# Stage A of a transformer block: prob's transposes and the scores behind the second qkv block, prefetch hints on the loops, the projection ahead of k's transposes

### What does this kernel compute?

```python
h = _ln(x, ln1_g, ln1_b) + (silu(t) @ W_ada.T + b_ada)
qkv = (h @ Wqkv.T).reshape(b, n, 3, H, HD)              # H, HD = 16, 64
q = _ln(qkv[:, :, 0].transpose(0, 2, 1, 3), qn_g, qn_b)
k = _ln(qkv[:, :, 1].transpose(0, 2, 1, 3), kn_g, kn_b)
v = qkv[:, :, 2].transpose(0, 2, 1, 3)
attn = softmax(einsum('bhnd,bhmd->bhnm', q, k) / sqrt(HD))
o = einsum('bhnm,bhmd->bhnd', attn, v).transpose(0, 2, 1, 3).reshape(b, n, H * HD)
x = x + o @ Wout.T
tok = x.reshape(-1, d)
gate = softmax(tok @ Wgate.T)                           # 8 experts
vals, idx = top_k(gate.T, bs // E)
y = gelu(_ln(tok[idx]) @ fc1 + b1s) @ fc2 + b2s         # per expert
tok = tok.at[idx].add(y * vals)
```

### Which lines change?

The loops of stage A are made with a hint at their back edge. On TensorE the transposes of prob move from behind the third qkv block to right behind the second one, ahead of the scores, and the scores' waits move to the last of those transposes; the projection moves ahead of k's transposes. ScalarE places the transposed probabilities ahead of the exponentials, and its gate copy ahead of the squares. VectorE's reductions, raw copies and sums of probabilities change places.

```diff
--- before.py
+++ after.py
@@ -214,7 +214,7 @@
         def over_tiles(eng, step):
             for i in range(PEEL):
                 step(i, i % UNROLL)
-            with eng.Fori(PEEL // UNROLL, (NT - AHEAD) // UNROLL) as j:
+            with nc.Fori(PEEL // UNROLL, (NT - AHEAD) // UNROLL, engines=(eng.engine,), hint_back_edge=True) as j:
                 for u in range(UNROLL):
                     step(j * UNROLL + u, u)
             for i in range(NT - AHEAD, NT + LAST_SKEW):
@@ -511,21 +511,21 @@
                     low_weights(NQK)
                     low_weights(NQK + 1)
                 copy_raw(1)
+                reduce(0)
                 subtract_max(0)
                 subtract_max(1)
-                reduce(0)
-                reduce(1)
                 copy_raw(2)
                 t = i - 6
                 if live(t):
                     dve.wait_ge(gate_full, t + 1)
                     need(dve, gexp_done, t)
                     nc.vector.tensor_reduce(g_max[:], logit, AX.X, ALU.max, negate=True).then_inc(gmax_done, 1)
+                copy_raw(3)
+                reduce(1)
                 sum_probs(0)
-                copy_raw(3)
-                sum_probs(1)
                 reduce(2)
                 reduce(3)
+                sum_probs(1)
                 guess(i, u)
                 if live(t):
                     r = (u - 6) % 4
@@ -686,17 +686,17 @@
                         nc.scalar.copy(v_sb[:, r, half * BANK:(half + 1) * BANK],
                                        qkv_bank[1 + half][:]).then_inc(v_done, 1)
 
-                square(0)
-                square(1)
                 t = i - 6
                 if live(t):
                     act.wait_ge(gt_full, t + 1)
                     need(act, gate_full, t)
                     nc.scalar.copy(tokT[:], tr_bank[1][:, 0:D].rearrange("p (k n) -> p k n", n=P)).then_inc(tokT_done, 1)
+                square(0)
+                place_probs(0)
+                place_probs(1)
+                square(1)
                 exponential(0)
-                place_probs(0)
                 exponential(1)
-                place_probs(1)
                 if live(t):
                     act.wait_ge(tok_meaned, t + 1)
                     need(act, half_done, 2 * (i + LN_AHEAD))
@@ -814,9 +814,11 @@
                                                     pT[seq, c, j, :], start=True, stop=True)
                 last.then_inc(pv_full, 1)
 
-            def four_transposes(i, k, src, full):
+            def four_transposes(i, k, src, full, ready=None):
                 tr_wait(pe, i, k)
                 for c in range(4):
+                    if c == 3 and ready is not None:
+                        ready(i)
                     last = nc.tensor.transpose(tr_bank[k % 2][:, c * P:(c + 1) * P], src[:, c * P:(c + 1) * P], ident)
                 last.then_inc(full, 1)
 
@@ -856,14 +858,17 @@
                         last = nc.tensor.transpose(tr_bank[1][:, k * P:(k + 1) * P],
                                                    tok[:, (u - 6) % 4, k * P:(k + 1) * P], ident)
                     last.then_inc(gt_full, 1)
-                qkv(i, u, 1, scores_ready)
+                qkv(i, u, 1)
+                t, r = i - 4, (u - 4) % 2
+                if live(t):
+                    for half in range(2):
+                        pe.wait_ge(prob_done, 2 * t + half + 1)
+                        four_transposes(i, 2 + half, prob[:, r, half * BANK:(half + 1) * BANK], pt_full,
+                                        scores_ready if half else None)
+                else:
+                    scores_ready(i)
                 scores(i, u)
                 qkv(i, u, 2)
-                t, r = i - 4, (u - 4) % 2
-                if live(t):
-                    for half in range(2):
-                        pe.wait_ge(prob_done, 2 * t + half + 1)
-                        four_transposes(i, 2 + half, prob[:, r, half * BANK:(half + 1) * BANK], pt_full)
                 qkv(i, u, 3)
                 t = i - 6
                 if live(t):
@@ -883,12 +888,12 @@
                     project(i, u)
                 attend(i, u)
                 qkv(i, u, 5)
+                if not tail:
+                    project(i, u)
                 if live(t):
                     for half in range(2):
                         pe.wait_ge(qkn_done, NQK * t + 2 + half + 1)
                         four_transposes(i, 6 + half, raw[:, r, (2 + half) * BANK:(3 + half) * BANK], kt_full)
-                if not tail:
-                    project(i, u)
 
             over_tiles(pe, step)
 
```

More of the change, by code:

```diff
@@ L858, in step @@
                     last.then_inc(gt_full, 1)
-                qkv(i, u, 1, scores_ready)
-                scores(i, u)
-                qkv(i, u, 2)
+                qkv(i, u, 1)
                 t, r = i - 4, (u - 4) % 2
@@ L865, in step @@
                         pe.wait_ge(prob_done, 2 * t + half + 1)
-                        four_transposes(i, 2 + half, prob[:, r, half * BANK:(half + 1) * BANK], pt_full)
+                        four_transposes(i, 2 + half, prob[:, r, half * BANK:(half + 1) * BANK], pt_full,
+                                        scores_ready if half else None)
+                else:
+                    scores_ready(i)
+                scores(i, u)
+                qkv(i, u, 2)
                 qkv(i, u, 3)
```

### What did one profiled run look like?

How to read it: one execution, slowest core, us unless ns; L and a number is a source line. 1 busy time by engine, 2 the same in 40 slices (tenths; PEclk the granted TensorE clock), 3 DMA queues, 4 the chain that set the end, 5 groups by cost and what they waited for, 6 DMA issues and landing times. The chain is left out here.

```text
span 1816.7 us, 49273 instructions
## 1 busy us (share of the span) xinstructions
PE 1605.7 (88%) x17136; PEld 1373.6 (76%) x17136; DVE 1284.8 (71%) x2854; ACT 1066.1 (59%) x2219; POOL 963.7 (53%) x1601
## 2 busy tenths in 40 slices
PE   5999899999999899899999999997546999999998
PEld 4787787777778777787777778786445998888897
DVE  8877777767867777777867867765586666657753
ACT  3767666756766666666766766765203555554453
POOL 6754454554455455454555445553203776656773
PEclk8999999999999999999999999998656999999999
DMA  4000010010010010010010001000200443333332
GB/s 136 19 22 25 26 36 26 28 34 26 25 33 29 25 34 28 25 37 26 25 37 26 25 30 32 22 28 28 91 23 25 94 95 83 83 66 66 78 71 24
DMA packets 56740, 76.94 MB, mean 42 GB/s; under 512 B 8160, under 2 KB 50400, under 8 KB 54496
## 3 DMA queue, kind: packets, MB, share of 16 engines
q1 hardware_dynamic: 44256, 56.92, 9.7%
q0 software_dynamic: 12288, 17.05, 5.8%
HBM read 48.51 MB, written 25.43 MB: 41 GB/s over the span
## 5 line engine op out<-in xcount | busy, mean ns | idle before, releaser
L769 PE MATMUL bank<-w_hi,h_hi 128*128 128x512 f32 x768 | 340.9, 444 | 27.4 <-issue 23.1
L337 POOL TENSOR_TENSOR prob<-prob,p_inv 128x512 f32<-128x512 f32 x128 | 133.7, 1044 | 402.2 <-DVE p_inv L495 402.2
L769 PE MATMUL bank<-w_lo,h_hi 128*128 128x512 f32 x768 | 310.1, 404 | 0.0
L769 PE MATMUL bank<-w_hi,h_lo 128*128 128x512 f32 x768 | 309.2, 403 | 0.0
L349 POOL TENSOR_TENSOR raw<-raw,rstd 128x512 f32<-128x512 f32 x256 | 259.6, 1046 | 5.0
L647 ACT ACTIVATE sq<-raw 128x512 f32<-128x512 f32 x256 | 154.0, 624 | 155.5 <-DVE raw L458 155.2
L820 PE MATMUL bank<-const_sb,raw 128*128 128x128 f32 x1024 | 147.1, 276 | 80.0 <-ACT pT L666 79.2
L458 DVE COPY raw<-bank 128x512 f32<-128x512 f32 x256 | 174.5, 682 | 54.4 <-PE bank L769 52.1
L820 PEld LDWEIGHTS bank<-const_sb,raw 128*128 128x128 f32 x1024 | 118.6, 145 | 102.9 <-issue 94.2
L769 PEld LDWEIGHTS bank<-w_hi,h_hi 128*128 128x128 f32 x768 | 148.5, 193 | 58.4 <-issue 25.4
L666 ACT COPY pT<-bank 64x256 f32<-64x256 f32 x512 | 187.9, 367 | 6.1
(11 more groups left out here) (150 smaller groups left out, 4338.4 us busy)
## 6 DMA issues: line engine op xcount, KB each, us to landing
tokx<-row SPq DMA_DIRECT2D x64, 132.0 KB, 1.8
xs<-in_x SPq DMA_DIRECT2D x64, 128.0 KB, 2.2
xr<-in_x SPq DMA_DIRECT2D x64, 128.0 KB, 2.2
out_x<-tok SPq DMA_DIRECT2D x64, 128.0 KB, 2.0
f_raw<-in_fc1T SPq DMA_DIRECT2D x8, 1024.0 KB
f_raw<-in_fc2T SPq DMA_DIRECT2D x8, 1024.0 KB, 5.0
raw<-in_wqkvT SPq DMA_DIRECT2D x4, 512.0 KB, 5.6
v_sb<-in_wqkvT SPq DMA_DIRECT2D x2, 512.0 KB, 8.0
```

The lines of the kernel that those rows point to most:

```text
L337: nc.gpsimd.tensor_tensor(part, part, p_inv[:, half, :].unsqueeze(2).broadcast_to((P, HB, SEQ)), ALU.mult).then_inc(prob_done, 1)
L769: last = nc.tensor.matmul(qkv_bank[b % 3][:], hh[:, r, k, :], ww[:, k, cut], start=n == 0, stop=n == 3 * KD - 1)
```

### How fast was the old version?

| | us |
|---|---|
| median of 3 runs | 1821.69 |
| the profiled execution | 1818.61 |
| its span | 1816.7 |
| PE (TensorE) busy | 1605.7 (88%) |
| DVE (VectorE) busy | 1284.8 (71%) |
| ACT (ScalarE) busy | 1066.1 (59%) |
| POOL (GpSimd) busy | 963.7 (53%) |

### What was predicted before the run?

The prediction took TensorE to bound stage A: 1821.7 us less 69 for the wait on ScalarE's copies and 13 for the back edges gave 1739.7, predicted as 1740 us, range 1720 to 1770 (8 times in 10).

### Faster or slower?

Run time went down by 5.9%.

The changed kernel takes 1715.82 us (median of 4 runs, 1710.03 to 1717.96) against 1822.35 us before, on the same chip: a ratio of 0.941, 95% interval 0.9385 to 0.9435, or 106.5 us less. The prediction was 1740 us with a range of 1720 to 1770, so the direction was right and the gain was larger than the range allows. The profiled execution took 1717.28 us, with a span of 1715.3 us.

What follows compares the result with a forecast made beforehand.

Steps and rivals of the forecast that it cites:

- the mechanism: TensorE's wait before q's second transposes, 79.2 us over the run, should go once ScalarE's eight copies run ahead of the exponentials.
- The step that failed: Stage A, TensorE's wait for ScalarE's copies before q's second transposes: 69 of its 79.2 us would be taken back.
- new waits: TensorE in stage A, possibly on bank 3 or VectorE: 0.1 to 0.2 us a step, 10 us allowed.
- The second term: Back edges of stage A's four-tile loop: the hint removes 1.7 us at 13 edges at most, 13 of 23.1 us counted.
- a help to VectorE: Projection ahead of k's transposes: VectorE gets its result about 0.8 us earlier, giving back part of its used slack.
- The other side of the forecast: VectorE becomes the bound, bank 3 late by over 1.3 us in some 60 steps, hint useless: about 1827 us; slower, chance 0.04.

### Why the gain was larger than predicted

What the prediction had right is the mechanism. TensorE stopped once a step, before the second half of q's transposes, because ScalarE's copies of the transposed probabilities stood behind exponentials that need the same step's scores. With the copies ahead of the exponentials they end 2 us before they are needed. The wait fell from 79.2 us to 0.3 us, and the kernel before with nothing but prob's transposes ahead of the scores and ScalarE's new order took 0.9516 of the time before, 88 us less. That is the main cause of the 106.5 us. With ScalarE's old order put back into the changed kernel it took 1993.03 us, so TensorE's part alone is not enough. ScalarE's part alone was not run. An estimate from the timelines: in one step before, prob's transposes start at 649.15 us and q's second half would have been due near 652.2; the eight copies take 3.0 us and begin 0.6 us after the first transpose, so they would have ended some 0.6 us late.

The step that failed is the size of that term: "of the 79.2 us I take back 69, leaving 10 for new waits of 0.1 to 0.2 us a step". The term measured 88 us, and both parts of it were off:

- No new waits came. The read of x's transposes, which had to free the bank, ends at 595.65 in one step of the changed kernel (the row below) and prob's transposes start at 595.99. In the whole run they waited 0.9 us for it.
- A stop costs more than its idle row. In the profile before, TensorE is idle for 1.19 us at the stop, but the step shortened by 1.39 us, from 18.68 to 17.29, all of it between the first q transpose and the next qkv block. In an unbroken run the next matmul starts some 0.4 us after the first of four transposes; ahead of a stop they are counted as busy for their full 0.63 us. Over 63 stops, 0.20 us is 13 us. The term was to be 63 x 1.39 = 88 us, which is what the runs show.

```profile
595.05 0.60 DVE L432 SCALAR_TENSOR_TENSOR hf<-bank,col_sb,shift 128x128 f32<-128x128 f32 x2
```

The second term was the hint, 13 us of the 23.1 us of idle at the loop's back edges, of which there are twelve and not 13. Taking the hint out of the changed kernel cost 12 us (17 by the ratios), 10 us of it idle and the rest by the clock, so its size came out near, but by luck. The edges without the hint idle 28.6 us in the new order, 5.5 us more than before, so from the kernel before to the changed one their idle fell by 4.6 us only, and the prediction left the clock out. In the kernel before, the hint alone saved 29 us: 20 us of idle, and the rest by the clock. Before, TensorE idled 1.7 to 2.2 us at each edge and in nine of the twelve cases its matmuls then ran at the 1.2 GHz level for a few microseconds. In the timeline of the kernel before at one edge, they start 0.43 us apart, and 0.23 us apart once the clock is back:

```profile
604.00 0.69 PE L769 MATMUL bank<-w_hi,h_hi 128*128 128x512 f32 x1 [1.75 <-issue]
604.48 0.63 PE L769 MATMUL bank<-w_lo,h_hi 128*128 128x512 f32 x1
604.91 0.63 PE L769 MATMUL bank<-w_hi,h_lo 128*128 128x512 f32 x1
...
607.75 0.39 PE L769 MATMUL bank<-w_lo,h_hi 128*128 128x512 f32 x1
607.98 0.39 PE L769 MATMUL bank<-w_hi,h_lo 128*128 128x512 f32 x1
```

A pass of the loop that opened with such a drop took 78.7 us and one without 77.1 us, so a drop costs about 1.6 us. With the change there were two drops in the loop, and with the hint alone none. The parts add up: 88 us for the stop, 4.6 us of idle at the edges and some 11 us for seven drops fewer are 104 of the 106.5 us.

The prediction also counted the projection's move, ahead of k's transposes, as a help to VectorE. It was a loss. With k's transposes put back ahead of the projection, and everything else as changed, the kernel took 1695.94 us, a ratio of 0.932 against 0.941: the move costs 16 to 20 us. It gives VectorE its result earlier, but VectorE was not what TensorE waited for, and it takes much of the hint's worth away: the twelve edges idle 18.5 us in all with the move and 1.1 us without. An edge with the projection last, of the kernel before with the hint alone, where the edge stopped TensorE at all:

```profile
660.69 0.28 PE L835 MATMUL bank<-wo_hi,o_lo 128*128 128x256 f32 x1
661.49 0.49 PE L769 MATMUL bank<-w_hi,h_hi 128*128 128x512 f32 x1 [0.53 <-issue]
```

and one of the changed kernel, with k's transposes last:

```profile
482.02 1.03 PE L822 MATMUL bank<-const_sb,raw 128*128 128x128 f32 x8
...
485.31 0.49 PE L769 MATMUL bank<-w_hi,h_hi 128*128 128x512 f32 x1 [2.26 <-issue]
```

The program has the same length in both, and the trace shows the sequencer passing the branch with 16 weight loads (1.7 to 1.8 us of work) still ahead of the array in both. The records of the instruction queue (q8 in the profile) show what differs: the moment at which the fetch of 16 KB of instructions nearest to the branch begins. With k's transposes put back ahead of the projection it begins 0.2 to 0.7 us before TensorE's sequencer reaches the branch, at all twelve edges. In the changed kernel it begins 0.5 to 1.6 us behind that at nine of the twelve, which idle 1.4 to 2.3 us, and just at the branch at the other three, which idle 0.5 to 0.8 us. Why the order of the last two groups moves this fetch stays open. Without the hint the order makes little difference (25.5 us of idle with the projection last and 28.6 with k's transposes last, in kernels that differ in VectorE's order too).

The other side of the forecast, that VectorE's chain would become the bound, did not come. VectorE's waits for the projection fell from 139.8 to 6.4 us between 200 and 1100 us, so its slack there is nearly gone, but it still waited 69.2 us for qkv's banks. With k's transposes put back ahead of the projection it waited 49.4 us for the projection, so part of its slack went to the projection's move and not to the shorter step. With VectorE's old order the step was 17.29 us all the same.

The Trainium skill, on the page "Runtime: NRT & Kernel Launch", section "Instruction fetch mechanics", says that a taken branch to a block of instructions that isn't held makes the engine fetch it before it can go on. The runs agree in kind: in the kernel before, without the hint, each of the twelve back edges cost 1.7 to 2.2 us of idle and a block was fetched 1.0 to 1.6 us after the sequencer reached the branch; with the hint alone no edge idled over 0.6 us, and the block's fetch began between 0.8 us ahead of the branch and 0.1 us behind it.

### What carries over to other kernels?

Price a stop of TensorE by the distance between the starts of the instructions ahead of it and behind it, against the same run unbroken, and not by the idle row alone; here it was 1.39 us against 1.19. When an engine in order holds copies that free a bank, put them ahead of work that hangs on this step's products, and check every bank that the move makes needed earlier (with the new order on TensorE but ScalarE's gate copy and exponentials where they were, the kernel took 10% longer than before the change). When a change bundles several moves, time each one put back: here one of them cost 16 to 20 us inside a gain of 106.5.

### What did the runs show of the hardware that was not expected?

- A hint at a loop's back edge works on the chip: idle at TensorE's twelve edges fell from 23.1 to 2.8 us in the kernel before, and the time by 29 us.
- What the hint is worth hangs on what the engine runs last in the loop: 1.1 us of idle in all with the projection's 24 matmuls last, 18.5 us with eight transposes last, in programs of equal length. The idle of an edge follows the start of one 16 KB instruction fetch: 0.2 to 0.7 us before the branch in the first, up to 1.6 us behind it in the second.
- In the kernel before, an idle of 1.7 to 2.2 us at an edge was followed by a fall of TensorE's clock to 1.2 GHz in nine of twelve cases; with the edges at 0.6 us and less, in two kernels, there was none. The length of the idle alone does not decide it: three edges of 1.7 to 1.9 us in the kernel before, and one of 2.3 us in the changed kernel, had no fall.
